# Cross attention: the next batch's context loads move from SyncE's queue to ScalarE's, one piece at a time, and two value tiles go ahead of a key piece

## The diff under test

The three loads at a batch's start and the one in iteration 4 leave SyncE's list. A step N in the common list makes ScalarE wait for the slot and issue the load: piece 0 between the exponentials and the high halves of iteration 0, piece 1 at the same place in iteration 1, piece 2 behind iteration 1, piece 3 behind iteration 4 (in the first batch: piece 0 behind iteration 0, 1 and 2 behind iteration 1). SyncE issues queries and masks in iteration 3, behind the first transposition of pair 3. In iteration 1 of the later batches the jobs run V11, V12, K(1,3) where they ran K(1,3), V11, V12.

```diff
     if first:
...
-               + iteration(1, values_of(4, 5, 6, 7, 8, 9, 10, 11, 12), start=True))
+               + [("N", 0)] + iteration(1, values_of(4, 5, 6, 7, 8, 9, 10, 11, 12), start=True) + [("N", 1), ("N", 2)])
     else:
-        out = (iteration(0, keys_of(1, 1) + values_of(9) + keys_of(1, 2) + values_of(10))
-               + iteration(1, keys_of(1, 3) + values_of(11, 12)))
+        loads = [("N", j) for j in range(CTX_SLOTS)] if more else []
+        out = (iteration(0, keys_of(1, 1) + values_of(9) + keys_of(1, 2) + values_of(10), middle=loads[:1])
+               + iteration(1, values_of(11, 12) + keys_of(1, 3), middle=loads[1:2]) + loads[2:])
...
-    out += iteration(4, values_of(0, 1, 2, mark="'"), middle=[("C", 1)])
+    out += iteration(4, values_of(0, 1, 2, mark="'"), middle=[("C", 1)]) + [("N", 3)]
...
-                    if a.more:
-                        for j in range(SLOTS):
-                            sp.wait_ge(ctx_ready[j if j else NC - 1], b + 1)
-                            load_context(sp, io, keep, b + 1, j, j)
-                        sp.wait_ge(q_ready, b + 1)
-                        small(b + 1)
-                        sp.wait_ge(mask_ready, b + 1)
-                        mask(b + 1)
                     for p in range(NP):
                         if p or not a.first:
                             turn(a, p - 1, 1)
                         turn(a, p, 0)
                         if p == 1 and not a.first:
                             store(a)
+                        if p == SLOTS and a.more:
+                            sp.wait_ge(q_ready, b + 1)
+                            small(b + 1)
+                            sp.wait_ge(mask_ready, b + 1)
+                            mask(b + 1)
                         if p == 4:
                             if not a.first:
                                 sp.wait_ge(out_stored, 16 * b)
                                 sp.sem_inc(out_free, 1)
-                            if a.more:
-                                sp.wait_ge(ctx_ready[0], b + 2)
-                                load_context(sp, io, keep, b + 1, NC - 1, 0)
...
+                def load(a, j):
+
+                    act.wait_ge(ctx_ready[(NC - 1, 1, 2, 0)[j]], a.b + (2 if j == NC - 1 else 1))
+                    load_context(act, io, keep, a.b + 1, j, j % SLOTS)
+
                 def body(a):
                     n = 0
                     for s in a.steps:
+                        if s[0] == "N":
+                            load(a, s[1])
```

## What the kernel has to compute

```
x = x + cross(layernorm(x), ctx_1024, ctx_1024, mask, WQ, WK, WV, WO)
def cross(Q, K, V, mask, ...):
    q = split_heads(Q @ WQ_w.T + WQ_b)        # 8 x 16 x 64 x 32
    k = split_heads(K @ WK_w.T + WK_b)        # 8 x 16 x 1601 x 32
    v = split_heads(V @ WV_w.T + WV_b)
    scores = einsum('bhqd,bhkd->bhqk', q, k) / sqrt(32)
    scores = where(mask == 0, 1e-09, scores)
    out = einsum('bhqk,bhkd->bhqd', softmax(scores), v)
    return merge_heads(out) @ WO_w.T + WO_b
x = x + self_attention(layernorm(x)); x = x + experts(layernorm(x))
```

## Where the time went without the edit

| | |
|---|---|
| measured, median of 3 | 1494.58 us |
| profiled execution | 1491.01 us (span 1489.2 us) |
| TensorE products busy | 1279.2 us (86%) |
| VectorE busy | 903.6 us (61%) |
| ScalarE busy | 840.6 us (56%) |
| DMA queue of this stage, share of 16 engines | 53.1% |
| stretch 272 to 369 us (97 us): TensorE, VectorE, ScalarE busy | 87.32, 54.59, 59.18 us |
| the same stretch: DMA share, data rate | 0.55, 116 GB/s |

### Profiler output for the unedited kernel

The page is one execution under the profiler, slowest core; times in us unless marked ns, Lnnn a source line. Parts: engine busy times, 40 slices in busy tenths (PEclk is TensorE's granted clock), DMA queues, the critical chain, the costliest instruction groups (busy, mean ns, idle before and its releaser), DMA issues. The chain is left out here.

```text
span 1489.2 us, 27916 instructions
## 1 busy us (share of the span) xinstructions
PE 1279.2 (86%) x11594; PEld 816.5 (55%) x11594; DVE 903.6 (61%) x1363; ACT 840.6 (56%) x1006; POOL 70.6 (5%) x39
## 2 busy tenths in 40 slices
PE   5899799799799798997999838949845689999995
PEld 3455455455455454554555424727525478888883
DVE  5437547457457366475575514533468788999992
ACT  3447557467467475575676632601205468888882
POOL 0000000000000000000000000001002101221110
PEclk9999999999999999999999958975877789999998
DMA  6525735634655645647254562491014369999991
GB/s 237 139 39 101 152 60 96 158 73 92 141 76 106 150 92 134 103 92 162 51 104 81 97 186 86 130 204 35 1 36 185 133 245 349 370 369 359 370 312 43
DMA packets 310381, 221.43 MB, mean 149 GB/s; under 512 B 233808, under 2 KB 268240, under 8 KB 310096
## 3 DMA queue, kind: packets, MB, share of 16 engines
q1 hardware_dynamic: 307392, 211.87, 53.1%
q0 software_dynamic: 2848, 7.60, 2.7%
HBM read 149.18 MB, written 16.78 MB: 111 GB/s over the span
## 5 line engine op out<-in xcount | busy, mean ns | idle before, releaser
L656 PE MATMUL x_ring<-ctx_s,wk_s 128*128 128x402 f16 x1536 | 277.1, 335 | 5.8 <-DVE ctx_s L122 2.7
L656 PE MATMUL x_ring<-wv_s,ctx_s 128*128 128x512 f16 (+1 forms) x1248 | 280.3, 379 | 0.0
L1467 DVE SCALAR_TENSOR_TENSOR e_w<-e_raw,e_w 128x2048 f16<-128x2048 f32 x90 | 204.0, 2284 | 27.7 <-ACT e_w L1463 27.7
L656 PEld LDWEIGHTS x_ring<-ctx_s,wk_s 128*128 128x128 f16 x1536 | 150.3, 98 | 124.8 <-issue 5.6
L656 PEld LDWEIGHTS x_ring<-wv_s,ctx_s 128*128 128x128 f16 (+1 forms) x1248 | 123.4, 99 | 139.9
L596 DVE CUSTOM_DVE_ANT_0 x_prob<-x_prob,x_mask 128x1601 f32<-128x1601 f32 x64 | 116.8, 1825 | 103.6 <-issue 103.6
L1463 ACT ACTIVATE e_w<-e_raw 128x2048 f16<-128x2048 f32 x90 | 169.5, 1902 | 0.0
L1675 PE MATMUL e_ps<-e_outT,e_w 128*128 128x128 f16 x2880 | 165.5, 220 | 2.6 <-DVE e_w L1467 1.4
L1675 PEld LDWEIGHTS e_ps<-e_outT,e_w 128*128 128x128 f16 x2880 | 163.4, 99 | 3.3 <-DVE e_w L1467 1.6
L656 PE MATMUL x_ps_s<-x_kT,x_q_s 128*128 128x402 f16 x768 | 153.8, 353 | 11.2 <-issue 9.2
L495 ACT ACTIVATE x_prob<-x_ps_s,x_shift 128x1608 f32<-128x1608 f32 x64 | 102.4, 1601 | 86.2 <-PE x_ps_s L656 86.0
(11 more groups left out here) (247 smaller groups left out, 1235.2 us busy)
## 6 DMA issues: line engine op xcount, KB each, us to landing
e_raw<-in_w SPq DMA_DIRECT2D x90, 1024.0 KB, 7.5
ctx_raw<-in_ctxT SPq DMA_DIRECT2D x32, 804.0 KB, 6.7
x_mask_raw<-in_mask SPq DMA_DIRECT2D x16, 400.2 KB, 10.1
x_probT<-x_prob_s SPq DMA_TRANSPOSE x128, 4.0
scratch_k_rel<-p_x SPq DMA_DIRECT2D x8, 256.0 KB, 4.3
scratch_k_rel<-p_attnT SPq DMA_DIRECT2D x8, 256.0 KB, 4.3
scratch_q_rel<-p_x SPq DMA_DIRECT2D x8, 256.0 KB, 4.1
k_rel<-scratch_k_rel POOLq DMA_DIRECT2D x2, 1024.0 KB, 13.8
```

The source lines that it names most:

```text
L656: last = nc.tensor.matmul(out, a(i), b(j), start=(start and n == 0), stop=(stop and n == 2))
L1467: self.nc.vector.scalar_tensor_tensor(out=self.part(n, 1), in0=self.raw[:, n % RAW], scalar=W_SCALE, in1=self.part(n, 0), op0=ALU.mult, op ...
```

## Timing with the edit

Faster: a run takes 3.1% less time than it did.

The changed kernel takes 1449.02 us (median of 4 runs, 1439.67 to 1459.6) against 1495.41 us before (1492.98 to 1497.54): ratio 0.9692, 95% interval 0.9622 to 0.9763. The profiled execution took 1451.39 us, its span 1449.5 us, 39.7 us less than the span of before. In these runs the changed kernel's times scatter more: the run of 1439.67 us had a mean granted clock of 0.936, that of 1459.6 us one of 0.923. It leaves out the stage behind it, which no kernel of this document changes and which took 603.6 to 613.8 us in the seven traces.

A forecast was written before the change was run, and what follows sets the result against it. The prediction took TensorE to bound the cross attention, except for idling at batch boundaries. Its terms, -34 - 5 - 5 + 7 + 1 = -36 us, gave 1458.6 us, range 1446 to 1476.

The forecast's parts named there:

- The boundary wait: At batch boundaries: of TensorE's waits for transposed probabilities, 35.1 us lie nearly all there, and 34 us are removable.
- The slow products behind a stall: At four full stalls: about 1 us each of slow products, a little more in the scores behind: 5 us gain.
- Values ahead of the key piece: Values 11 and 12 before the key piece: attacks 16.7 us waited for VectorE's value halves; 5 us gain counted.
- The masks in iteration 4: Masks fly in three-job iteration 4, before pair 3's second transposition: about 1 us a batch, 7 us cost.
- ScalarE's issues: On ScalarE: about 0.7 us each, mostly in idle time; two delay the exponentials' high halves: 1 us cost.
- The forecast way to a slower kernel: ScalarE's issues block behind SyncE's transpositions, two per batch ahead of high halves: 56 us cost, 1513 us; slower at 0.05.
- The last batch: In the last batch, which loads nothing: 10.9 us of TensorE's waits for transposed probabilities stay.

## Afterwards

### Why the prediction was right

The forecast was 1458.6 us, range 1446 to 1476, faster at 0.92; 1449.02 us was measured. The main cause of the gain is that the three context pieces no longer leave in one bunch ahead of the transposition of the batch's last probabilities. With only the context loads put back as they were, 23.3 of the 37.4 us that the stretch (first to last product with the values) had lost came back, and the kernel took 1474.0 us. With the pieces spread, the queue that carries them made no difference that the traces can tell.

**The boundary wait, counted as 34 us: right.** A boundary is the place where one batch's last product with the values runs behind the next batch's start. The six waits of before at boundaries that load (7.73, 7.51, 2.68, 7.47, 0.97 and 7.63 us, 34.0 in all) are all gone. Pieces and masks made them together. The four long ones summed to 30.3 us; with only the context loads put back these four were 12.6 us, with only queries and masks put back 12.1 us. What mattered of the pieces is when they fly. Issued by SyncE, but one at a time as the change does it, they left the stretch at 744.5 us against the changed kernel's 742.8; issued together by ScalarE they made it 754.1 us, with boundary waits of 1.14 to 2.06 us. The Trainium skill says in "DMA: Bandwidth & Descriptors", section "Issuing engines are not separate DMA queues", that transfers begun by either engine end up on the same 16 DMA engines and interleave. By that, ScalarE's queue should not shelter a transposition by itself, and the waits of 1.14 to 2.06 us behind ScalarE's bunch agree.

**The slow products behind a stall, 5 us: too small.** At the four full boundaries they cost 1.5 to 2.6 us each, 7.9 us in all. At the second one the product took 2.26 us before and 1.30 after, 0.96 us, and the scores behind it 2.89 and 2.21 us, another 0.68: 1.64 us. That closes the account of this boundary. From the first product of one batch to that of the next it was 103.43 us before and 94.98 after, a gain of 8.45. The wait of 7.51 and the 1.69 for the values went, 0.34 for the key piece and 2.05 for the masks came, which makes 6.81, and the slow products are the other 1.64. The prediction had priced the product and little for the scores. The scores of before:

```profile
291.02 2.89 PE L656 MATMUL x_ps_s<-x_kT,x_q_s 128*128 128x402 f16 x12
```

The granted clock says why they were slow. Columns of this view of before: stretch of time, its length, busy time of TensorE's products, its weight loads, VectorE, ScalarE and GpSimd with the instructions of each, granted clock, DMA share, GB/s.

```profile
279.00:281.00 2.00, 2.00 (x11) 0.89 (x10) 0.64 (x1) 1.97 (x3) 0.00 (x0) 1.00 1.05 388
289.00:291.00 2.00, 2.00 (x39) 2.00 (x40) 0.00 (x0) 0.00 (x0) 0.00 (x0) 0.50 1.18 240
294.00:296.00 2.00, 2.00 (x13) 1.09 (x12) 0.41 (x2) 1.56 (x2) 0.00 (x0) 1.00 0.00 0
```

It is 1.00 (2.4 GHz) ahead of the 7.51 us of idleness and 0.50 (1.2 GHz) for the products behind. The Trainium skill says in "TensorE: Matmul & The Clock Gate", section "What's actually happening", that a gate lets through half of the pulses, 1.2 GHz, after idleness, and these rows agree.

**Values ahead of the key piece, counted as 5 us: too small.** The prediction took 16.7 us of waits, a row that also holds idle time of the weight loads, and gave most of them back to the wait for the key piece. The wait of TensorE's products was 12.9 us, it fell to 1.4, and the new wait for key halves is only 2.3 us (0.34 at a time), since the key piece is emptied while the 39 matmuls of the product run. That is 9.2 us. With the order alone put back the 12.9 us returned and the 2.3 us went, and the stretch grew by 10.0 us.

**The masks in iteration 4, counted as 7 us: the step that missed most.** Six waits of 1.82 to 2.24 us, 12.2 in all, stand where that iteration had 1.06 us before, 11.1 us more. The first batch has one of 1.48 us at the same place, for which the profile names no releaser. It was there in every kernel that issues the masks in iteration 3 and in neither of the two that do not, so it belongs to them too: 12.6 us. The iteration was rightly named; its slack was not read. In the second batch the values' three jobs end at 221.62 us (start 213.69, 7.93 us) and the product waits until 223.67. With queries and masks at the batch's start again the waits sat at the boundary instead, 12.1 us, so this cost belongs to the 0.93 MB, at either of the two places tried.

**ScalarE's issues, counted as 1 us: no cost shown.** The prediction took 0.7 us for one issue, from three on SyncE in 2.23 us. On ScalarE the 28 issues took 384 ns each in the median (shortest, median, longest):

```profile
L106 ACTq DMA_DIRECT2D ctx_raw<-in_ctxT x28: 374/384/519, 66.7 to 712.1; - x28
```

With the same issues moved to SyncE, at about the same times, the stretch was not shorter (744.5 us). The forecast way to a slower kernel, in which ScalarE's issue blocks behind SyncE's transpositions for 4 us, never came up: the longest issue was 519 ns.

**The last batch, counted as unchanged: missed by a little.** Its waits for transposed probabilities rose from 10.9 to 15.1 us, while the batch from its first product to its last took 64.33 us against 62.46. The runs do not say why; in each of the other five kernels it took 64.1 to 65.3 us.

The sum with the measured sizes: 34.0 + 7.9 + 9.2 - 12.6 = 38.5 us, less 1.9 in the last batch is 36.6, against 37.4 measured. The forecast sum of 36 came so close partly by luck: two gains taken too small (7 us) met a cost taken too small (5.6 us) and the last batch (1.9 us), and the 1 us counted for ScalarE's issues did not show. The medians differ by 46 us; the 9 us beyond the stretch are within the scatter of the changed kernel's runs, and only one of these was traced.

### What to carry to other kernels

When a small transfer that something waits for shares the DMA engines with a prefetch, look first at when the prefetch flies and only then at whose queue carries it; a piece per iteration hid where three together lengthened a boundary by 1.3 to 6.3 us, slow products included. Put last in a group of jobs the one whose result is needed one step later, not the one that the very next product needs. A transfer that is moved takes its wait along unless the new place has slack for it, which the timeline shows beforehand.

### What the runs showed of the hardware

The third and the fifth boundary gained little (from the first product with the values of one batch to that of the next 105.11 and 103.41 us before, 102.39 and 103.00 after), and both kernels show ahead of them a wait that nothing in the profile releases. After:

```profile
359.81 4.20 PE L658 MATMUL x_ps_s<-x_kT,x_q_s 128*128 128x402 f16 x12 [4.35 <-issue]
```

It comes where TensorE's list of steps returns to the head of its loop over pairs of batches, 9.2 us in two places before and after, and the scores behind it take 4.20 us instead of 2.21. Before, 4.67 us of it and 2.68 us of DMA wait behind it at the third boundary make 7.35, about a full boundary's wait; so it probably had hidden most of the DMA wait there, and it still stands. All seven kernels show it, 4.35 to 5.59 us at a time. The Trainium skill, "Runtime: NRT & Kernel Launch", section "Instruction fetch mechanics", says that a taken branch out of the fetched window has to wait for its instructions. The place of the 4.35 us agrees; that this is the cause is not shown, since no run here took the loop away.

The length of a wait alone does not say whether the clock falls behind it. Two rows of the kernel with the context loads alone put back:

```profile
535.98 2.26 PE L663 MATMUL x_ps_o<-x_v,x_probT 128*128 128x64 f16 x39 [2.18 <-DMA x_probT<-x_prob_s]
...
690.39 1.31 PE L663 MATMUL x_ps_o<-x_v,x_probT 128*128 128x64 f16 x39 [2.74 <-DMA x_probT<-x_prob_s]
```

Behind the wait of 2.18 us the granted clock was 0.50, behind that of 2.74 us 1.00; it was 1.00 ahead of both. With only queries and masks put back, a wait of 2.81 us was also followed by products of 1.31 us.
